# Matmuls on a constant tile during the waits of the norm stages and of the last pair's recurrence, in a two-layer block on eight cores

### What is the reference?

```
def _layernorm(x, eps=1e-05): return (x - mean(x)) / sqrt(var(x) + eps)

x = L0_attn_x                                   # 4 x 512 x 256
x = x + _L0_attn_ref(_layernorm(x), ...)        # gated linear memory, 16 heads of 16
x = x + _L0_ffn_ref(_layernorm(x), ...)         # rmsnorm, attention (16 heads of 128), rmsnorm, 16 experts, top 4
x = x + _L1_attn_ref(_layernorm(x), ...)        # gated delta rule, 16 heads of 128
x = x + _L1_ffn_ref(_layernorm(x), ...)         # silu(x Wg) * (x Wu), hidden 1024, then Wd

# the recurrence in _L1_attn_ref, over tokens
S = S * ge_t[..., None]
kv = einsum('bhk,bhkv->bhv', k_t, S)
upd = (v_t - kv) * b_t[..., None]
S = S + einsum('bhk,bhv->bhkv', k_t, upd)
o_t = einsum('bhk,bhkv->bhv', q_t, S) * scale
```

### Which lines change?

A tile of 128 x 512 values (`K.spare`, fp32r) is made by one ScalarE activation in the first block. `fill(count)` issues that many matmuls of 512 columns on it. In a norm stage they write a bank of their own, that nothing reads: 4 after the mean, 1 after the first half's variance, 14 after the second's. In part C they are issued for the last pair alone, into a bank that part A no longer uses: one after each step of the recurrence, and more around it.

```diff
@@ -142,13 +142,21 @@
     return wide.broadcast_to(shape)
-def norm_stage(nc, name, K, src, dst, centred, eps_col, weight_col=None, first=0, mask_padding=False, parts=None, then=None):
+def fill(nc, K, out, count):
+    for _ in range(count):
+        nc.tensor.matmul(out, K.spare[:, 0:P], K.spare[:], start=True, stop=True)
+def norm_stage(nc, name, K, src, dst, centred, eps_col, weight_col=None, first=0, mask_padding=False, parts=None, then=None, fills=(4, 1, 14)):
     NT = 2
+    FILLS = fills
     TILE = (T - first) // NT
     with ExitStack() as ctx:
         signals = ctx.enter_context(Signals(nc))
@@ -163,6 +171,7 @@
         rstd = sb("rstd", [P, T])
         ps_mean = [ctx.enter_context(nc.psum_tensor(f"{name}_psm{t}", [P, 512], F32)) for t in range(NT)]
         ps_var = [ctx.enter_context(nc.psum_tensor(f"{name}_psv{t}", [P, 512], F32)) for t in range(NT)]
+        ps_fill = ctx.enter_context(nc.psum_tensor(f"{name}_psf", [P, 512], F32))
         mean_ready, centre_ready, square_ready, var_ready = (sem(n) for n in ("mean", "centre", "square", "var"))
         logvar_ready, rstd_ready, normed = (sem(n) for n in ("logvar", "rstd", "normed"))
         high_ready, low_ready = sem("high"), sem("low")
@@ -192,11 +201,13 @@
                     for k in range(KC):
                         mm = nc.tensor.matmul(ps_mean[t][:, 0:TILE], mean_mat, src[:, k, tok(t)], start=k == 0, stop=k == KC - 1)
                     mm.then_inc(mean_ready, 1)
+            fill(nc, K, ps_fill[:], FILLS[0])
             for t in range(NT):
                 pe.wait_ge(square_ready, t + 1)
                 for k in range(KC):
                     mm = nc.tensor.matmul(ps_var[t][:, 0:TILE], mean_mat, squares[:, k, tok(t)], start=k == 0, stop=k == KC - 1)
                 mm.then_inc(var_ready, 1)
+                fill(nc, K, ps_fill[:], FILLS[1 + t])
         @block.scalar
         def _(act):
@@ -1572,6 +1583,11 @@
                             mm = nc.tensor.matmul(bank_t[b][:, q * CH:(q + 1) * CH], ts[:, b, q, :], both, start=True, stop=True)
                         mm.then_inc(b_tl.sem, 1)
+            def spare(i, count):
+                if i == PAIRS - 1:
+                    fill(nc, K, bank_a[0][:], count)
             def Cp(i, s, k):
                 p = i % 2
                 ci = s - 1
@@ -1582,6 +1598,7 @@
                         for c in range(NC_):
                             mm = nc.tensor.transpose(bank_t[b][:, c * CH:(c + 1) * CH], chunks(tm, b)[:, c, :], eye)
                         mm.then_inc(c_turned.sem, 1)
+                    spare(i, 4)
                 if s == 0 and k < PB:
                     b = k
                     pe.wait_ge(*b_ks.at(i, 2 * (LEVELS - 1) + b + 1))
@@ -1606,6 +1623,7 @@
                         for b in range(PB):
                             mm = nc.tensor.matmul(bank_c[0][:, b * P:(b + 1) * P], kq[p][:, 0, at(b)], state[:, b, :], start=True, stop=True)
                         mm.then_inc(c_rl.sem, 1)
+                        spare(i, 1)
                     if k == 1:
                         if ci > 0:
@@ -1623,16 +1642,20 @@
                             for b in range(PB):
                                 mm = nc.tensor.matmul(bank_c[1][:, b * P:(b + 1) * P], chunks(kst, b)[:, ci, :], u[:, b, :], start=True, stop=True)
                             mm.then_inc(c_sl.sem, 1)
+                            if ci < OC0:
+                                spare(i, 1)
                         if ci >= OC0:
                             for b in range(PB):
                                 nc.tensor.matmul(bank_c[0][:, b * P:(b + 1) * P], state[:, b, :], kq[p][:, 1, at(b)], start=True, stop=False)
                                 mm = nc.tensor.matmul(bank_c[0][:, b * P:(b + 1) * P], u[:, b, :], chunks(bt[p], b, OC)[:, ci - OC0, :], start=False, stop=True)
                             mm.then_inc(c_ol.sem, 1)
+                        spare(i, 3 if ci == NC_ - 1 else 0)
                 if s == NC_ + 1 and k < PB:
                     b = k
                     pe.wait_ge(*c_sq.at(i, b + 1))
                     nc.tensor.matmul(bank_c[b][:, 0:HALF_T], mean, onorm[:, b, :], start=True, stop=True).then_inc(c_nl.sem, 1)
+                    spare(i, 4 * k)
                 if s in (NC_ + 2, NC_ + 3) and k < KC:
                     b, m = s - NC_ - 2, k
@@ -2100,8 +2123,9 @@
         K.vec = sb("vec", [P, V_COUNT, KC])
         memory_in = [sem("memory_in0"), sem("memory_in1")]
         K.att_w_in = [sem(f"att_w_in{s}") for s in range(ATTN_SLOTS)]
-        loaded, causal_in, stored = sem("loaded"), sem("causal_in"), sem("stored")
+        loaded, causal_in, stored, spare_made = sem("loaded"), sem("causal_in"), sem("stored"), sem("spare_made")
         K.router_in = sem("router_in")
+        K.spare = ctx.enter_context(nc.sbuf_tensor("spare", [P, T], F32R))
         W = DeltaWeights(nc, ctx, dram["delta_w"])
@@ -2143,6 +2167,12 @@
                         sp.dma_start(memory_w[:, 0:W_I], dram["l0w"][:, 0:W_I]).then_inc(memory_in[0], 16)
                         sp.dma_start(memory_w[:, W_I:], dram["l0w"][:, W_I:]).then_inc(memory_in[1], 16)
                         sp.wait_ge(loaded, 64)
+                    @block.scalar
+                    def _(act):
+                        act.wait_ge(loaded, 64)
+                        nc.scalar.activation(K.spare[:], K.mats[:, 0:T // P, :].rearrange("p m n -> p (m n)"), ACT.Copy).then_inc(spare_made, 1)
+                        act.wait_ge(spare_made, 1)
                 norm_stage(nc, "ln0", K, X, XN, True, EPS5)
                 memory_stage(nc, K, X, XN, memory_w, memory_in)
```

### Where does the old version spend its time?

The page is one execution under the profiler, slowest core; times in us unless marked ns, Lnnn a source line. Parts: engine busy times, 40 slices in busy tenths (PEclk is TensorE's granted clock), DMA queues, the critical chain, the costliest instruction groups (busy, mean ns, idle before and its releaser), DMA issues. The chain is left out here.

```text
span 959.9 us, 16202 instructions; the slowest of 8 cores (954.3 to 959.9 us)
## 1 busy us (share of the span) xinstructions
PE 849.1 (88%) x4826; PEld 682.4 (71%) x4826; DVE 612.9 (64%) x1291; ACT 572.4 (60%) x1276; POOL 516.1 (54%) x754
## 2 busy tenths in 40 slices
PE   4975999999959999766899999999999999989668
PEld 2433777777747888534788889888888888878556
DVE  3533455555535988466888787888978788755111
ACT  2855555555426666457676868768586676744332
POOL 0012555544413866123978787786878778786000
PEclk8977999999969999987999999999999999999659
DMA  5202245111013221061100101010010110000000
GB/s 158 62 1 72 89 175 213 46 45 45 1 36 95 73 71 49 1 179 57 51 22 5 49 23 62 24 62 1 24 61 25 61 34 2 10 4 1 1 0 12
DMA packets 20133, 48.05 MB, mean 50 GB/s; under 512 B 4656, under 2 KB 7856, under 8 KB 19152
## 3 DMA queue, kind: packets, MB, share of 16 engines
q1 hardware_dynamic: 20048, 47.02, 15.4%
HBM read 46.68 MB, written 0.33 MB: 49 GB/s over the span
## 5 line engine op out<-in xcount | busy, mean ns | idle before, releaser
L2065 POOL TENSOR_TENSOR dl_kq<-dl_kq,dl_dec 128x256 f32<-128x256 f32 x112 | 81.7, 729 | 70.1 <-PE dl_k L1537 70.1
L1537 PE MATMUL dl_k<-dl_kq,dl_ks 128*128 128x128 f32 (+1 forms) x896 | 110.2, 275 | 3.0 <-POOL dl_ks L2068 2.0
L1537 PEld LDWEIGHTS dl_k<-dl_kq,dl_ks 128*128 128x128 f32 x896 | 106.2, 191 | 4.8 <-issue 2.7
L1502 PE MATMUL dl_a<-XN_part,dl_w_part 128*128 128x512 f32 (+2 forms) x384 | 84.1, 357 | 8.5 <-DVE dl_yq L1872 5.1
L793 POOL TENSOR_TENSOR att_prob<-att_prob,att_inv 128x128 f32<-128x128 f32 (+1 forms) x64 | 45.5, 719 | 66.6 <-DVE att_inv L822 66.6
L2068 POOL TENSOR_TENSOR dl_ks<-dl_ks,dl_dec 128x256 f32<-128x256 f32 x112 | 80.8, 721 | 0.0
L1779 ACT ACTIVATE dl_z<-dl_t 64x128 f32<-64x128 f32 x192 | 52.0, 271 | 36.3 <-PE dl_t L1563 32.7
L1502 PEld LDWEIGHTS dl_a<-XN_part,dl_w_part 128*128 128x128 f32 x384 | 59.5, 193 | 18.4 <-DVE dl_yq L1872 7.1
L1951 DVE TENSOR_TENSOR dl_tm<-dl_tm,dl_t 128x256 f32<-128x256 f32 x112 | 46.0, 415 | 37.5 <-PE dl_t L1572 36.4
L1155 POOL TENSOR_TENSOR moe_up_part<-moe_up,moe_up_part 128x512 fp32r<-128x512 f32 x25 | 35.5, 1422 | 57.8 <-ACT moe_up_part L1097 57.8
L1563 PEld LDWEIGHTS dl_t<-dl_tm,dl_mt 128*128 128x128 f32 x384 | 47.4, 190 | 21.0 <-issue 14.1
(11 more groups left out here) (268 smaller groups left out, 2294.2 us busy)
## 6 DMA issues: line engine op xcount, KB each, us to landing
dw_proj<-in_delta_w SPq DMA_DIRECT2D x8, 1152.0 KB, 5.7
att_w<-in_attn_w SPq DMA_DIRECT2D x16, 512.0 KB, 4.6
moe_up<-in_ff_up SPq DMA_DIRECT2D x5, 1024.0 KB, 6.9
dl_beta<-beta_rows SPq DMA_DIRECT2D x16, 256.0 KB, 3.4
moe_down<-in_ff_down SPq DMA_DIRECT2D x5, 512.0 KB, 8.0
dw_out<-in_delta_w SPq DMA_DIRECT2D x8, 256.0 KB, 5.4
moe_share<-route_rows SPq DMA_DIRECT2D x8, 256.0 KB, 3.4
moe_up<-in_ff_up SPq DMA_DIRECT2D x1, 1280.0 KB, 7.6
```

Source lines behind the costliest of these rows:

```text
L1502: mm = nc.tensor.matmul(out[:, 0:width], w_parts[w][:, b, (KC * m + c) * P:(KC * m + c + 1) * P], rhs(x, c), start=n == 0, stop=n == len(p ...
L1537: mm = nc.tensor.matmul(bank_k[b][:, c * CH:c * CH + reads * HALF], ks[p][:, at], second, start=True, stop=True)
L2065: nc.gpsimd.tensor_tensor(halves_of(keys, 1), halves_of(keys, 1), bcast(d[:, :, 0], 2, half), ALU.mult).then_inc(b_kd.sem, 1)
```

### How long did it take before?

| | before |
|---|---|
| median of 3 runs (lowest to highest) | 961.91 us (959.16 to 1005.29) |
| profiled execution, its own time | 961.71 us |
| its span, slowest core (all cores) | 959.9 us (954.3 to 959.9) |
| PE busy | 849.1 us, 88% |
| DVE / ACT / POOL busy | 64% / 60% / 54% |
| mean granted TensorE clock, slowest core | 0.938 |

### What did the forecast say?

Bound by latency chains with short TensorE turns, then stages where TensorE never idles, both partly at half clock. Terms 10.5 + 3 + 0.9 = 14.4 us took 961.9 to 947.5; predicted 947 us, range 939 to 957.

### Faster or slower?

Run time went down by 0.61%.

Against the kernel before, the changed one takes 0.9939 of the time (95% interval 0.9925 to 0.9953): 954.3 to 956.5 us where before stood at 959 to 962, about 5.9 us less. The median of all its six executions is 989.05 us (before 961.64), because three of them, in which the four cores of one die (0 to 3 or 4 to 7) ran at a lower granted clock than the other four, took 1,022 to 1,033 us; the ratio leaves such executions out, of both kernels.

The account below looks back on a forecast made before the run.

Parts of the forecast that it names:

- the early part: Stages before the last recurrence: experts after rms2 about 3 us, delta after ln2 0.9, ln0 and attention nothing.
- ln3: The norm before feed-forward: its own matmuls save 0.8 us; the whole tail loses 1 to fills running into matmul or barrier.
- the recurrence is a chain with free slots, and the clock sets its steps: Last pair's recurrence: fills fit its 0.5 us waits; a four-matmul step takes 0.68 us at full clock, 1.22 at half.
- if the clock holds there: Condition in the last pair's recurrence: eight steps save 0.5 us each, 4.2; two groups of output matmuls about 1.8.
- norm's mean and output projection, and feed-forward: After the recurrence: mean and projection, 3.78 us at half clock, save about 2.3; feed-forward's first 5 us save 2.4.
- ln0: nothing: First norm: 1.5 us won in the memory stage, 0.9 lost making the tile, 0.6 to fills outlasting the norm.
- experts after rms2, 3 us: Experts stage behind the rms2 norm, taken as TensorE bound: fills save about 3 us.
- before attention, nothing: Wait before attention: TensorE idles 10.00 us and 14 fills cover only 3, so nothing is won.
- ln2 and delta, 0.9: Delta's first four 512-column matmuls, 3.57 us at half clock: 1.8 us saved at even odds, so 0.9.
- The rival, 967 us: Clock does not hold; half-clock fills pass the end of ln0, rms2 and ln3 by 1 to 3 us each; no chance given.

Follow-up runs that it names:

- the late fills alone: The full change without the fills of ln0, ln1, rms2 and ln2, against the kernel before: ratio 0.9922, 953.1 to 955.0 us.
- the early ones alone: Only the tile and the fills of ln0, ln1, rms2 and ln2, none in recurrence or ln3, against the kernel before: ratio 0.9994.

### Why the prediction missed: the right direction, less than half the size

The forecast was 947 us, 14.4 us less than before, with a range of 939 to 957. The kernel took 954.3 to 956.5 us, inside the range, but the gain was 5.9 us, 0.61% instead of 1.5%. The main cause of the gain is that TensorE's granted clock stays at 2.4 GHz, or falls for a shorter time, in the last 60 us: with the late fills alone the kernel took 0.9922 of the time before, with the early ones alone 0.9994. The main cause of the shortfall is the early part, where 4 us were forecast and half a us was left, together with a recurrence in which seven of eight cores still fell to 1.2 GHz. On the mean core of the profiled executions 8.0 us of the 14.4 arrived; short were the recurrence by 2.4, experts by 1.9, the start of the kernel (tile, ln0, memory) by 1.2 and ln3 by 0.6. The slowest core, which is the time, won 2.9 less again (5.1).

- **Right: the recurrence is a chain with free slots, and the clock sets its steps.** Steps of four matmuls took 0.68 to 0.71 us at the full clock and 1.22 to 1.23 at half, and where the clock held, the last recurrence took 16.5 us against 22.3 on the cores that before ran all but its first steps at half clock: 5.8 us, where 4.2 for the steps and 1.8 for the output matmuls had been forecast (eight steps at the 0.5 us it wrote are 4.0, at the 0.54 between 0.68 and 1.22 they are 4.3). The Trainium skill, TensorE: Matmul & The Clock Gate, section "What's actually happening", says that the throttled state is the default and that activity releases it; the trace agrees, with 0.50 to 0.52 from 896 to 904 us before (core 1), where TensorE only took short turns, and 1.00 over the same steps with the first wait filled (core 5, 896 to 904 us).
- **Wrong in size: "if the clock holds there".** It was priced as if it held on every core. With the full change the recurrence took 16.5 us on one core, 17.5 on four and 19.8 on three, 18.2 in the mean, so 3.6 us were won instead of 6.0 (the cores before, too, were not all at half clock throughout: 20.7 to 22.3 us). The hole was one wait of 1.23 us in the first chunk, in which ScalarE loads an activation table and computes the gate before the solve's result; it had one fill, and on each of the seven cores the first slow step was among the three behind it. With five fills there, all eight cores took 16.5 us, in the one execution profiled.
- **Right: norm's mean and output projection, and feed-forward.** 2.3 and 2.4 us forecast, 2.0 and 2.7 measured on the mean core.
- **Wrong: ln3.** Its matmuls at full clock were to save 0.8 us, with 1 taken off for late fills in the whole tail. They did run at full clock, eight for the mean in 1.13 us instead of 2.05 (on five cores before), but the stage became 0.8 us longer, since 14 fills outlast VectorE's last operation (to 927.68 us against 926.41 on the slowest core) and the barrier waits for them: with 7 it took 7.0 us instead of 7.9 and feed-forward stayed at 25.6.
- **Wrong: "ln0: nothing".** It was put at 1.5 won in the memory stage against 0.9 for the tile and 0.6 for fills that outlast the norm. Measured on the mean core: memory 0.8 won, the tile 0.5 lost (0.3 with the tile alone), ln0 1.5 longer. The term for the outlasting fills fits only if they start where the variance ended before; but the mean's matmuls run at half clock at the start of the kernel, so do the first of the four fills behind them, and they push the variance back (its matmuls end at 15.95 us on the slowest core, 14.34 on the slowest before). VectorE's last operation came only 0.7 us later (17.64 against 16.93), so the 14 fills, which ended at 19.13, outlast it by 1.5 us instead of 0.6. With 7 fills at the end ln0 took 12.0 us, with none 11.9.
- **Wrong in size: experts after rms2, 3 us.** 1.1 us on the mean core. The fills raised the clock, but it fell again over the barrier and the router's sixteen 16-column matmuls, so the first experts' group on core 4, the slowest, still took 2.91 us for six where 1.56 is the full-clock price; it took 2.59 to 2.91 on all eight cores. On core 4 rms2 itself is led by four fills at half clock (2.05 us). The windows of that core show the clock up at 280 and down again at 288:

```profile
280.00:284.00 4.00, 4.00 (x18) 3.32 (x17) 2.01 (x5) 2.52 (x6) 0.00 (x0) 0.93 0.00 0
...
288.00:292.00 4.00, 4.00 (x13) 3.42 (x13) 2.69 (x5) 2.26 (x5) 1.55 (x2) 0.50 0.92 302
```

- **Right: before attention, nothing.** ln1 took 14.5 us before and after, and attention's first twelve matmuls 5.46 us on five cores in both.
- **Near in number, by luck: ln2 and delta, 0.9.** It was 1.8 us for delta's first four matmuls at full clock, at even odds. The clock was up on seven cores of eight and the four took 1.88 us instead of 3.57, so most of 1.7 us should have come; ln2 and the whole delta stage won 0.4 + 0.2. Where in the 482 us of delta the rest went was not followed.
- **Missed altogether: the time is the slowest core's.** The mean core won 8.0 us, the slowest 5.1 (959.9 to 954.8), because the spans, 5.6 us apart before, were 12.8 apart. All cores run the same instructions; where the clock falls and rises in them differs from core to core. Of the 12.8 us between core 1 and core 4, attention with rms2 makes 3.5 (its first twelve matmuls took 4.41 and 5.46 us), memory 2.4, the recurrence 2.2, ln0 1.5, experts 1.4 and ln2 1.2. In experts both cores started at half clock, but on core 1 the clock rose within the second group (1.75 us for six, 2.68 on core 4):

```profile
core 1: 942.0 us, clock 0.980
...
core 4: 954.8 us, clock 0.962
```

```profile
280.70 2.90 PE L1059 MATMUL moe_g<-XN_part,moe_up_part 128*128 128x512 f32 x6
283.40 1.75 PE L1059 MATMUL moe_u<-XN_part,moe_up_part 128*128 128x512 f32 x6
```

  Over all executions counted the mean core won 6.8 us and the slowest 5.4, 1.4 us apart, so about half of the 2.9 us belongs to the two executions profiled.

- **The rival, 967 us,** with the clock not holding and fills passing the end of ln0, rms2 and ln3 by 1 to 3 us each: the second half of it came true in ln0 (1.5 us) and ln3 (0.8), and took back 2.3 us, about a quarter of the 8.3 that the recurrence, the output projection and feed-forward gave.

### What carries over to other kernels?

Fill a TensorE-poor chain only where the matmuls behind it bound the time, and size the fills by the shortest wait of the chain and by its longest: one wait of 1.23 us left nearly empty brought the clock down on seven of eight cores and cost up to 3.3 us, while fills that run past the last real operation of a stage lengthen it at the barrier. How many are needed differs by stage: 7 at the end were enough in ln0 and ln3; in ln2, where the wait behind them is 4.4 us or more, they did not keep the clock up on any core, and 14 did on seven of eight. Count them at the clock they will really run at, which was the low one at the start here. On several cores forecast the slowest one, not the mean: in the profile of the full change the clock held on some cores and fell on others, and the slowest won 5.1 us where the mean won 8.0.

### What did the runs show of the hardware?

- The clock fell where TensorE was thin and never idle for long. Before, core 1's clock fell at 896 us after waits no longer than 1.5 us (in the 4 us before, the engine was busy for 1.39); with fills in each step and no wait over 0.8 us it held through the recurrence on all cores.

```profile
core 1: us, PE busy (x) PEld busy (x) DVE busy (x) ACT busy (x) POOL busy (x), PEclk, DMA share, GB/s
892.00:896.00 4.00, 1.39 (x8) 1.04 (x8) 0.37 (x2) 2.80 (x6) 0.00 (x0) 1.00 0.00 0
```

```profile
894.88 0.71 PE L1624 MATMUL dl_c<-dl_u,dl_kst 128*128 128x128 f32 x4 [1.47 <-ACT dl_u L1807]
```

- A clock kept up in one place can fall in the next. With fills in the recurrence, 36 cores of five kernels were looked at. 21 of them kept the clock through it, and on 14 of these it fell at the start of ln3; on the 15 whose clock had fallen in the recurrence and come back it never fell there. The fall cost 1.6 us of ln3 with 14 fills at its end (9.5 against 7.9 us) and 1.3 with 7 (7.9 against 6.6). So part of what the recurrence wins is lost again; why it falls there was not tried.
- The moment of the fall is not tied to the program. In one execution of one program the recurrence took 16.5 us on one core and 19.8 on another. The Trainium skill, TensorE: Matmul & The Clock Gate, section "What's actually happening", says that the hardware's observation runs freely and does not restart with the kernel, so that the turn depends on where the first matmul lands in it; the spread from core to core agrees.
- A granted clock of 0.81 occurred as well. With the first wait filled, cores 0 and 1, of one die, show 0.81 in the feed-forward stage, in which TensorE never idled (windows of core 0), and groups of four matmuls took 1.22 us there instead of 1.03:

```profile
core 0: us, PE busy (x) PEld busy (x) DVE busy (x) ACT busy (x) POOL busy (x), PEclk, DMA share, GB/s
...
928.00:936.00 8.00, 8.00 (x33) 6.79 (x32) 0.43 (x1) 2.49 (x8) 0.00 (x0) 0.82 0.01 2
936.00:944.00 8.00, 8.00 (x32) 6.80 (x31) 1.28 (x3) 1.77 (x5) 0.00 (x0) 0.81 0.00 0
```

  What sets it off was not tried. It cost those two cores a little over 3 us of the feed-forward stage.
